# Reordering three instruction streams in a two-layer mixture-of-experts kernel

**Profile.** How to read it: one execution, slowest core, us unless ns; L and a number is a source line. 1 busy time by engine, 2 the same in 40 slices (tenths; PEclk the granted TensorE clock), 3 DMA queues, 4 the chain that set the end, 5 groups by cost and what they waited for, 6 DMA issues and landing times.

```text
span 383.6 us, 8045 instructions
## 1 busy us (share of the span) xinstructions
PE 279.0 (73%) x2275; PEld 226.8 (59%) x2275; DVE 185.6 (48%) x691; ACT 150.8 (39%) x415; POOL 163.7 (43%) x190
## 2 busy tenths in 40 slices
PE   0645898979999999705643415478997999999930
PEld 0433566669999999602321203156786999999930
DVE  4489843514444444248663736343303544444415
ACT  1122544406665555306522121314322666555510
POOL 6127777102444444527106354441600444444430
PEclk9999998798999999955665655659998999999985
DMA  7716951353111111160000101010335311111128
GB/s 210 244 33 180 271 106 50 78 131 93 36 38 36 37 37 36 43 226 0 1 28 28 55 29 56 28 55 8 105 75 128 99 38 36 38 37 36 38 77 285
DMA packets 33379, 30.36 MB, mean 79 GB/s; under 512 B 5037, under 2 KB 27866, under 8 KB 33338
## 3 DMA queue, kind: packets, MB, share of 16 engines
q1 hardware_dynamic: 27712, 20.30, 19.0%
q0 software_dynamic: 4544, 9.38, 7.8%
q10 hardware_dynamic: 1082, 0.16, 0.3%
HBM read 15.31 MB, written 12.42 MB: 72 GB/s over the span
## 4 chain that ended last, share of the span: by engine, by line
PE 58%; DVE 16%; POOL 6%; issue 5%; DMA 5%; SPq 4%; ACT 3%; POOLq 0%; DVEq 0%; ACTq 0%
PE ps L1053 21%; PE ps L934 6%; PE ps L935 6%; PE ps L936 6%; PE ps L1009 5%; POOL sorted L397 3%; PE ps L968 3%; DMA w1raw<-routed 2%; PE ps L1034 2%; PE ps L1010 2%; SPq L308 2%; DVE rows L636 2%; PE ps L1085 2%; DVE bn L621 2%; PE ps L958 1%
## 5 line engine op out<-in xcount | busy, mean ns | idle before, releaser
L405 POOL DMA_INDIRECT routed<-y,xg x78 | 74.7, 958 | 112.6 <-DVE y L785 109.0
L499 ACT ACTIVATE h<-ps,b1T 128x128 f32<-128x128 f32 x312 | 89.1, 369 | 77.1 <-PE ps L936 75.7
L397 POOL DMA_INDIRECT sorted<-rows,slot x64 | 64.4, 1006 | 58.9 <-DVE slot L732 41.3
L1053 PE MATMUL ps<-w,h 128*128 x624 | 88.8, 286 | 0.4
L1053 PEld LDWEIGHTS ps<-w,h 128*128 128x128 f32 x624 | 75.4, 191 | 8.9 <-issue 2.6
L934 PE MATMUL ps<-xgT,w 128*128 128x128 f16 x312 | 59.0, 225 | 0.0
L935 PE MATMUL ps<-xgT,w 128*128 128x128 f16 x312 | 59.0, 224 | 0.0
L936 PE MATMUL ps<-xgT,w 128*128 128x128 f16 x312 | 59.0, 224 | 0.0
L785 DVE TENSOR_SCALAR y<-ps,xg 128x128 f32<-128x128 f32 x78 | 27.4, 351 | 42.3 <-PE ps L1053 42.3
L778 DVE CAST xgT<-ps 128x128 f16<-128x128 f32 x78 | 22.7, 291 | 38.0 <-PE ps L936 34.3
L1009 PEld LDWEIGHTS ps<-w,h_sh 128*128 128x128 f32 x256 | 35.5, 204 | 7.0 <-issue 3.1
(11 more groups left out here) (142 smaller groups left out, 344.8 us busy)
## 6 DMA issues: line engine op xcount, KB each, us to landing
xg<-sorted SPq DMA_DIRECT2D x78, 65.0 KB, 1.9
w1raw<-routed SPq DMA_DIRECT2D x8, 512.0 KB, 5.2
w1raw<-in_L_ffn_Wfc SPq DMA_DIRECT2D x1, 2048.0 KB, 9.3
rows<-rows SPq DMA_DIRECT2D x8, 256.0 KB, 2.7
routed<-y,xg POOLq DMA_INDIRECT x78, 2.3
sorted<-pads SPq DMA_DIRECT2D x16, 65.0 KB
xs<-in_L_attn_x SPq DMA_DIRECT2D x4, 256.0 KB, 4.1
sorted<-rows,slot POOLq DMA_INDIRECT x64
```

What stands on the lines that cost most here:

```text
L397: pool.indirect_dma_start(out=sorted_dram[layer][:, :], out_offset=bass.IndirectOffsetOnAxis(ap=slot[:, r, k, t:t + 1], axis=0), in_=rows[ ...
L405: pool.indirect_dma_start(out=routed_dram[layer][:, :], out_offset=bass.IndirectOffsetOnAxis(ap=xgt_i[:, i, C:C + 1], axis=0), in_=y[:, i ...
L499: ins = act.activation(h[:, i % H_BUFS, at], bank(i % UP_BANKS)[:, at], ACT.Gelu_apprx_tanh, scale=un_reg, bias=b1T[:, ds(e * J + j, 1)])
L1053: ins = pe.matmul(to, h[:, i % H_BUFS, j * P:(j + 1) * P], w2f[:, ds(e * HID + j * C, C)], start=(j == 0), stop=(j == J - 1))
```

**Old kernel.**

| what | value |
|---|---|
| median of the runs | 383.22 us |
| the profiled execution: time, span | 385.36 us, 383.6 us |
| PE busy | 279.0 us, 73% of the span |
| DVE, POOL, ACT busy | 185.6, 163.7, 150.8 us |
| chain that ended last: PE, DVE, POOL, issue | 58%, 16%, 6%, 5% |
| mean granted TensorE clock | 0.86 |

**Reference program.**

```python
x = x + 0.5 * ffn(layernorm(x))
x = x + attn(layernorm(x))        # sigmoid gates, a linear scan over 512 steps, + its input
x = x + 0.5 * ffn(layernorm(x))   # same weights as the first

def ffn(xf):                      # 2048 tokens of 128, hidden 512, 8 experts, top 2
    shared = new_gelu(xf @ Wfc_s + bfc_s) @ Wproj_s + bproj_s
    probs = softmax(xf @ Wr)
    topk_p, topk_i = top_k(probs, 2); topk_p /= topk_p.sum(-1)
    routed = sum(gate[:, e] * (new_gelu(xf @ Wfc[e] + bfc[e]) @ Wproj[e] + bproj[e]) for e in range(8))
    return shared + routed
```

**Change tried.** It changes the order of instructions in the blocks of GpSimd, ScalarE, VectorE and TensorE, and two PSUM bank numbers that the new order needs. In layer 1, `ln_rstd` of the next batch stands before the first four sends of a round rather than between the two fours. In layer 0, routing of batch 0 stands before the shared weights' peak is spread, the statistics of batch 3 before both; the peak of the routed weights is taken between the routes of batches 2 and 3; the rank of batch 3 comes after the first shared batch; and the weight conversions are laid over the third shared batch.

```diff
+GATE_BANKS = (4, 7)
-        peakT_ps = [bank(b, P) for b in (3, 7)]
-        peak_ps = [bank(b)[:, P:P + 1] for b in (3, 7)]
+        peakT_ps = [bank(b, P) for b in (3, 6)]
+        peak_ps = [bank(b)[:, P:P + 1] for b in (3, 6)]
...
 # GpSimd, layer 1
                 if r == 0:
                     ln_rstd(1, 0)
-                dispatch(1, r, 0)
                 if r + 1 < ROUNDS:
                     ln_rstd(1, r + 1)
+                dispatch(1, r, 0)
                 dispatch(1, r, 1)
...
 # ScalarE, layer 0
             sh_act(0, 0, 1)
-            tanh_gap(0, 3)
             sh_act(0, 0, 2)
             sh_act(0, 0, 3)
             move_gates(0, 0)
+            sh_act(0, 1, 0)
+            tanh_gap(0, 3)
+            sh_act(0, 1, 1)
+            sh_act(0, 1, 2)
+            sh_act(0, 1, 3)
             move_gates(0, 1)
             for j in range(J):
-                sh_act(0, 1, j)
+                sh_act(0, 2, j)
+                high_weights(j)
             move_gates(0, 2)
             move_gates(0, 3)
             for j in range(J):
-                sh_act(0, 2, j)
-            for j in range(J):
-                high_weights(j)
                 sh_act(0, 3, j)
             routed_tiles(0)
...
 # VectorE, layer 0
             ln_norm(0, 0)
-            shared_peak()
             first_stats(2)
             ln_norm(0, 1)
+            first_stats(3)
+            shared_peak()
+            route(0, 0)
             spread_peak(0)
-            route(0, 0)
             ln_norm(0, 2)
+            make_gates(0, 0)
             split_shared()
-            first_stats(3)
-            make_gates(0, 0)
-            route(0, 1)
             ln_norm(0, 3)
             low_xT(0, 0)
+            route(0, 1)
             make_gates(0, 1)
             small_weights()
+            low_xT(0, 1)
             route(0, 2)
-            low_xT(0, 1)
             make_gates(0, 2)
+            routed_peak()
+            low_xT(0, 2)
             route(0, 3)
+            spread_peak(1)
             make_gates(0, 3)
-            low_xT(0, 2)
-            tile_table(0)
-            low_xT(0, 3)
-            routed_peak()
-            spread_peak(1)
             scales(1)
             dve.memset(pick[:, 0, 0:1], 0.0).then_inc(scales_ready, 1)
+            low_xT(0, 3)
             sh_add(0, 0)
-            for q in range(NB):
-                low_weights(q)
-            for g in range(1, NB):
-                sh_add(0, g)
+            tile_table(0)
+            low_weights(0)
+            low_weights(1)
+            sh_add(0, 1)
+            low_weights(2)
+            low_weights(3)
+            sh_add(0, 2)
+            sh_add(0, 3)
             routed_tiles(0)
...
 # TensorE, layer 0
             turn_peak(0)
+            rank(0, 0)
             spread_peak(0)
-            rank(0, 0)
             prepare_weights()
...
             for j in range(J):
                 sh_first(0, 0, j)
-            rank(0, 3)
             turn_gates(0, 0)
-            turn_gates(0, 1)
             pe.wait_ge(shared_w2_loaded, 16)
             pe.wait_ge(b2_ready, 1)
             sh_rest(0, 0)
+            turn_peak(1)
+            rank(0, 3)
+            turn_gates(0, 1)
+            spread_peak(1)
+            sh_rest(0, 1)
             turn_gates(0, 2)
             turn_gates(0, 3)
-            sh_rest(0, 1)
-            pe.wait_ge(gatesT_ready, NB)
-            turn_peak(1)
-            spread_peak(1)
             sh_rest(0, 2)
             sh_rest(0, 3)
             routed_tiles(0)
```

More of the change, by code:

```diff
@@ L465, in move_gates @@
                 act.wait_ge(gates_turned, layer * NB + g + 1)
-                act.copy(gatesT[:, g * T_SEQ:(g + 1) * T_SEQ], bank(7)[0:E + 1, :]).then_inc(gatesT_ready, 1)
+                act.copy(gatesT[:, g * T_SEQ:(g + 1) * T_SEQ], bank(GATE_BANKS[layer])[0:E + 1, :]).then_inc(gatesT_ready, 1)
             def sh_act(layer, g, j):
@@ L987, in turn_gates @@
                 for t in range(TG):
-                    ins = pe.transpose(bank(7)[0:E + 1, t * P:(t + 1) * P], gates[:, g * TG + t, :], ident[:, :])
+                    ins = pe.transpose(bank(GATE_BANKS[layer])[0:E + 1, t * P:(t + 1) * P], gates[:, g * TG + t, :], ident[:, :])
                 ins.then_inc(gates_turned, 1)
```

**Effect.** Faster: a run takes 6.4% less time than it did.

The changed kernel takes 358.75 us (median of four runs, 357.64 to 359.18) against 383.24 us of the kernel before (median of four runs there, 381.38 to 384.82; the 383.22 above is the median of three of them): a ratio of 0.936, 95% interval 0.931 to 0.941, or 24.5 us less. Its profiled execution took 357.64 us, with a span of 355.9 us.

The account below looks back on a forecast made before the run. The prediction took the kernel as latency-bound where the change acts, by chains of waits between engines. Layer 1's 17.3 us and layer 0's near 7 us made together 24 us: 359.0 us, range 354 to 366.

Parts of the forecast that it names:

- The main cause: Layer 1: with rstd ahead of the sends, VectorE's three idle stretches (18.0 us) go, less 0.7 us: 17.3 us.
- The rounds: Layer 1: a round falls from about 20 to 14 us.
- eight sends and rstd still fit into a round: Layer 1: eight sends of about 1.27 us plus rstd fit the shorter round, so GpSimd does not become the limit.
- Where a little of it was lost: Layer 1, first round: the last gate product will not be ready that early, so 0.7 us is taken off.
- Layer 0: Layer 0's new order: sum near 7 us, less if TensorE falls to the lower clock after the new stop.
- the earlier rank of the third token batch: Layer 0: routing batch 0 before the shared peak advances the rank of batch 2 by about 3.3 us.
- ranks and gates moved behind the first shared batch: Layer 0: ranking batch 3 and the second gates after the first shared batch drops some 1.5 us.
- the shorter stop of TensorE for the weights' peak: Layer 0: the stop for the peak (61.89 to 64.73) shrinks to about 2 us.
- The step that failed: Layer 0: weight conversions on ScalarE, spread over a whole batch, save about 2 us.
- a lower clock after the new stop: Layer 0: TensorE may fall to the lower clock after the new stop, as after the old; gain then under 7 us.
- The way to end slower: VectorE, held in batch 3's route, makes TensorE wait throughout layer 0; sends push rstd back: 386 us; chance of slower 0.02.

Follow-up runs that it names:

- the first part of layer 0: Kernel before, with only batch 0 routed ahead of the shared peak's spread and batch 3's statistics ahead of both: 379.02 us, ratio 0.988.
- the second part of layer 0 alone: Kernel before, start unchanged, with only the routed peak between routes 2 and 3, batch 3's later rank, spread weight conversions and needed banks: 379.94 us, ratio 0.991.

**Why the prediction was right.**

It forecast 359.0 us, and 358.75 were measured. That the two agree to 0.3 us is luck, since the runs of the changed kernel alone spread by 1.5 us; that the two layers gave what was forecast, within 1 us each, is not.

**The main cause** is the order on GpSimd in layer 1. VectorE normalised batch g+1 only after GpSimd had issued four sends of batch g and then computed rstd, the reciprocal deviation, and stood idle for it three times, 18.0 us in all. With rstd ahead of the sends and nothing else changed, the kernel took 366.81 us instead of 383.55, 16.7 us less; with all of the change but that, it took 376.89 us and the idle time was back with 18.1 us. The forecast for this was 17.3 us, between the 16.7 and the 18.1 us by which the time rises when the order is put back in the changed kernel.

**The rounds**, forecast to fall from 20 to 14 us, fell to 13.5 and 13.7. That eight sends and rstd still fit into a round was right: GpSimd is idle ahead of the next round's first send, and VectorE waits for rstd nowhere.

**Where a little of it was lost** was forecast wrongly. Of the 18 us, 0.7 were to be lost in the first round to a gate product. But in the changed kernel the first two rounds gave back 6.4 and 6.3 us, and the third 3.9; with rstd alone moved they gave 5.8, 6.3 and 3.7. So at most about 0.4 us went in the first round, and some 2 us in the third. There VectorE's rows are now ready before TensorE comes to them. Timelines of VectorE and of TensorE in the changed kernel:

```profile
220.02 1.11 DVE L639 TENSOR_SCALAR rows<-xs,moments,rstd 128x128 f32<-128x128 f32 x4
```

```profile
221.13 1.06 PE L994 MATMUL ps<-ident,gates 128*9 128x128 f32 x4
223.27 1.01 PE L994 MATMUL ps<-ident,gates 128*9 128x128 f32 x4 [1.08 <-ACT gatesT L467]
224.08 1.06 PE L964 MATMUL ps<-ident,rows 128*128 128x128 f32 x4
```

The rows end at 221.13 us and are turned at 224.08: in TensorE's order two transposes of gates, with a copy by ScalarE between them, stand ahead. In the kernel before, that work was done 3.6 us before the rows came:

```profile
251.35 1.12 PE L958 MATMUL ps<-ident,rows 128*128 128x128 f32 x4 [3.61 <-DVE rows L636]
```

That this order now costs the 2 us is read from the traces; no kernel was run without it.

**Layer 0** was forecast to give near 7 us, and by itself it gave 6.7 (376.89 us). Its terms, measured in the traces against the run in which only rstd was moved, which has the old layer 0 at a granted clock of 1.00: the earlier rank of the third token batch, 3.6 us (3.3 forecast); ranks and gates moved behind the first shared batch, 2.2 us (1.5 forecast: that batch ends at 46.02 us instead of 51.79, 5.8 earlier); and the shorter stop of TensorE for the weights' peak together with the weight conversions, 0.9 us (2.8 forecast). The stop alone went from 2.8 to 2.0 us, as forecast, so next to nothing is left for the conversions.

**The step that failed** is that the weight conversions on ScalarE, spread over a whole batch, would save about 2 us. The third shared batch had taken 11.4 us in the trace of the kernel before, and that was put down to conversions between its activations. It was the clock: in that execution TensorE was granted 0.55 from 64.7 to 72.3 us. With the same layer 0, conversions included, another execution kept 1.00 and needed 8.3 us; the changed kernel needs 8.1. The forecast also allowed for a lower clock after the new stop; none came. Here luck helped: the four terms as written sum to 7.6 us, one was about 2 us too large, and two others were 1 us too small together.

**The way to end slower** that the forecast named, VectorE held in the routing of the last token batch until the first shared batch is done, did set in as a wait, and cost little. VectorE's timeline of the changed kernel, and then TensorE's:

```profile
46.60 0.19 DVE L726 TENSOR_TENSOR slot_of<-ahead,ps 128x32 f32<-128x32 f32 x1 [4.30 <-PE ps L987]
```

```profile
46.02 0.27 PE L946 MATMUL ps<-ident,peak 128*1 128x128 f32 x1
...
47.73 0.38 PE L950 MATMUL ps<-peak_max,ones_row 1*128 1x1 f32 x2 [0.78 <-DVE peak_max L650]
```

VectorE stands for 4.3 us until the first shared batch is done, and TensorE is at work in that time. Then VectorE finishes the routing before it takes the peak, and TensorE stands for 0.8 us; it resumes the next batch at 48.04 us. So the wait cost at most these 0.8 us, which are part of the stop of 2.0.

**The profiled pair overstates the change**: the spans differ by 27.7 us (383.6 and 355.9), the medians by 24.5, and 3.1 us of the difference are that lower clock in the one execution.

**What to carry to other kernels.**

In an engine's program order, a short instruction that another engine needs at once belongs ahead of a run of long ones that nobody waits for yet: here 1.3 us of work behind four sends cost VectorE a wait of some 6 us a round. Look for waits that recur once per batch with the same length, and check that the engine that now goes first still fits into the shorter round. Before an expected gain is sized from a stretch of one trace, look at the granted clock there; if it is low, compare a second execution with the same order.

**What the runs showed of the hardware.**

After the same stop of TensorE, at the same time and in the same order of work, one execution (the kernel before) was granted 0.55 for 7.6 us, and another (only rstd moved, in layer 1) 1.00 throughout. Matmuls of 512 columns began 0.43 us apart in the first, so at 1.2 GHz, and 0.21 us apart in the second, so at 2.4 GHz:

```profile
67.80 0.63 PE L935 MATMUL ps<-xT,w 128*128 128x512 f16 x1
68.23 0.63 PE L936 MATMUL ps<-xT,w 128*128 128x512 f16 x1
```

```profile
66.42 0.38 PE L935 MATMUL ps<-xT,w 128*128 128x512 f16 x1
66.63 0.38 PE L936 MATMUL ps<-xT,w 128*128 128x512 f16 x1
```

The difference was 3.1 us. A third execution with the old order there (only the first part of layer 0 changed) kept 1.00 as well; these two ran on one chip, and whether the first ran on it too is not on record. The Trainium skill, "TensorE: Matmul & The Clock Gate", Part 1 (The HAM clock gate), says that the point at which the clock rises at the start of a kernel varies from run to run, since the hardware's watch of the engine's activity is not started with the kernel. That the clock differs between executions of the same order shows in these traces too, but for a fall in mid-kernel; the reason was not tested here.

The same shows in the attention stage, whose order no kernel changed. Windows from the moments of the last attention batch to those of batch 1 of layer 1: layer 0 alone, then the second part of layer 0 alone.

```profile
171.56:190.62 19.06, 12.40 (x38) 6.84 (x36) 11.53 (x43) 9.09 (x18) 2.84 (x3) 0.68 0.05 15
```

```profile
175.94:193.48 17.54, 10.88 (x38) 5.58 (x36) 11.53 (x43) 9.08 (x18) 2.84 (x3) 0.79 0.05 16
```

The instructions are the same (38 matmuls, 43 on VectorE), and PE's busy time and the length both differ by 1.5 us, at a granted clock of 0.68 and 0.79. A difference of that size between two single traces of this kernel says nothing about an order.
